# Cutting queries and keys into bf16 parts with TensorE and ScalarE, and the output bias as an identity product

**Profiler page.** How to read it: one execution, slowest core, us unless ns; L and a number is a source line. 1 busy time by engine, 2 the same in 40 slices (tenths; PEclk the granted TensorE clock), 3 DMA queues, 4 the chain that set the end, 5 groups by cost and what they waited for, 6 DMA issues and landing times.

```text
span 494.7 us, 12407 instructions
## 1 busy us (share of the span) xinstructions
PE 448.5 (91%) x4464; PEld 223.0 (45%) x4464; DVE 434.7 (88%) x1123; ACT 388.9 (79%) x731; POOL 210.5 (43%) x435
## 2 busy tenths in 40 slices
PE   1989369889999999999999999999999999999485
PEld 1344032345454454554555545545555544443252
DVE  4877865997999999999999999999999899757965
ACT  1865224568999999999999999999999778799152
POOL 6930038794635435373443635544354522210020
PEclk9979655658999999999999999999999999999958
DMA  4002899979988896988989798798979720000002
GB/s 135 1 0 81 218 295 359 359 236 362 317 267 256 252 349 222 301 284 249 280 258 341 223 301 278 236 285 262 335 231 285 228 76 5 4 2 0 0 1 85
DMA packets 82069, 102.14 MB, mean 206 GB/s; under 512 B 4884, under 2 KB 77916, under 8 KB 82008
## 3 DMA queue, kind: packets, MB, share of 16 engines
q1 hardware_dynamic: 81216, 100.86, 65.5%
q10 hardware_dynamic: 792, 0.50, 0.4%
HBM read 61.52 MB, written 39.44 MB: 204 GB/s over the span
## 4 chain that ended last, share of the span: by engine, by line
PE 78%; DVE 11%; DMA 3%; issue 3%; POOL 3%; ACT 2%; SPq 0%; DVEq 0%; ACTq 0%; POOLq 0%
PE ps L1354 24%; PE ps L1340 14%; PE ps L1331 10%; PE ps L1314 10%; PE ps L1290 6%; PE ps L1222 4%; PE ps L1231 2%; DVE far_max L1096 2%; PE ps L1371 2%; PE ps L1198 2%; DVE bias L1006 1%; DVE norms L948 1%; PE ps L1240 1%; DMA bias<-in_x 1%; DMA q<-max_row 1%
## 5 line engine op out<-in xcount | busy, mean ns | idle before, releaser
L881 ACT ACTIVATE probs<-ps 128x512 f32<-128x512 f32 x512 | 266.9, 617 | 13.3 <-PE ps L1340 11.9
L1314 PE MATMUL ps<-k,q 48*128 48x512 bf16 (+3 forms) x704 | 181.1, 336 | 1.8 <-DVE near_max L1093 1.1
L1093 DVE CUSTOM_DVE_ANT_0 score_copy<-ps,bias 128x512 bf16<-128x512 f32 x256 | 166.4, 688 | 10.3 <-PE ps L1314 7.4
L1096 DVE TENSOR_REDUCE far_max<-ps 128x1 f32<-128x512 f32 x256 | 165.6, 683 | 5.8 <-PE ps L1314 5.8
L1354 PE MATMUL ps<-probs,v_all 128*32 128x512 f32 x1024 | 137.2, 608 | 1.5 <-ACT probs L881 1.5
L1340 PE MATMUL ps<-q,k 51*128 51x512 bf16 (+3 forms) x704 | 132.1, 322 | 0.3 <-ACT qe_stage L874 0.2
L1331 PE MATMUL ps<-ident,bias 64*128 64x64 f32 x1408 | 112.1, 228 | 0.2
L1331 PEld LDWEIGHTS ps<-ident,bias 64*128 64x128 f32 x1408 | 105.6, 140 | 14.6 <-ACT probs L881 7.2
L874 ACT COPY qe_stage<-ps 128x512 f32<-128x512 f32 x128 | 74.5, 592 | 29.6 <-PE ps L1290 23.8
L1314 PEld LDWEIGHTS ps<-k,q 48*128 48x128 bf16 x704 | 55.7, 95 | 34.5 <-DVE far_max L1096 15.0
L688 POOL TENSOR_SCALAR_AFFINE_SELECT bias<-bias 128x384 f32<-128x384 f32 (+1 forms) x64 | 37.1, 580 | 64.9 <-DMA bias<-qe_dram 64.8
(11 more groups left out here) (102 smaller groups left out, 377.8 us busy)
## 6 DMA issues: line engine op xcount, KB each, us to landing
bias<-qe_dram SPq DMA_DIRECT2D x64, 768.0 KB, 7.8
qe_dram<-qe_stage SPq DMA_DIRECT2D x64, 512.0 KB, 8.9
q<-q_rows SPq DMA_DIRECT2D x32, 192.0 KB, 8.2
k<-k_rows SPq DMA_DIRECT2D x28, 102.0 KB
bias<-in_x SPq DMA_DIRECT2D x2, 512.0 KB, 5.7
out<-bias SPq DMA_DIRECT2D x4, 256.0 KB, 2.5
q_rows<-bias SPq DMA_DIRECT2D x1, 768.0 KB, 3.6
q_rows<-late_rows SPq DMA_DIRECT2D x1, 768.0 KB, 11.3
```

The lines of the kernel that those rows point to most:

```text
L881: act.activation(probs[:, 4 * (n % 2) + t, :], ps[:, from_bank, :], ACT.Exp).then_inc(t_freed, 1)
L1093: dve.tensor_tensor_reduce(score_copy[:, t, :], ps[:, from_bank, :], bias[:, s, h, qt, :], 1.0, -3.0e38, ALU.add, ALU.max, near_max[:, par ...
L1096: dve.tensor_reduce(far_max[:, par, tile:tile + 1], ps[:, from_bank, :], AX_X, ALU.max).then_inc(s_freed, 1)
L1314: yield pe.matmul(out, q_set[rows, s, h, P * qt:P * qt + P], keys, start=True, stop=True)
```

**Old kernel.**

| what | before |
|---|---|
| median of 3 runs | 492.98 us |
| the profiled execution, and its span | 496.51 us, 494.7 us |
| busy share of TensorE, VectorE, ScalarE, GpSimd | 91%, 88%, 79%, 43% |
| chain that ended last, by engine | TensorE 78%, VectorE 11%, DMA 3%, GpSimd 3%, ScalarE 2% |
| TensorE busy in 50 to 60, 60 to 70, 70 to 80 us | 2.30, 6.12, 8.26 of 10 us |
| granted TensorE clock in the same stretches | 0.68, 0.50, 0.50 |
| VectorE busy in 80 to 90, 90 to 100 us | 7.35, 9.86 of 10 us |
| TensorE busy in 460 to 470, 470 to 480 us | 4.18, 8.57 of 10 us |
| granted TensorE clock in the same stretches | 1.00, 0.51 |

**Computes.**

```python
# x: (2, 1024, 128); H = 16 heads, G = 4 key groups, hd = 8; s, h, g of the FFN have M = 64 channels, 16 units each
x = x + 0.5 * ffn(layernorm(x))
x = x + attention(layernorm(x))
x = x + 0.5 * ffn(layernorm(x))

def ffn(x):
    s = x @ Win + bin_
    h = relu(s[..., None] * W1 + b1)
    g = einsum('btmh,mh->btm', h, W2) + b2
    return g @ Wout + bout

def attention(x):
    q = heads(x @ Wq.T) * (1.0 / hd) ** 0.5
    k, v = groups(x @ Wk.T), groups(x @ Wv.T)
    dist = clip(pos[None, :] - pos[:, None], -127, 127) + 127
    scores = einsum('bhqd,bhkd->bhqk', q, k) + einsum('bhqd,kqd->bhqk', q, E[dist])
    out = einsum('bhqk,bhkd->bhqd', softmax(scores), v)
    return out @ Wo.T
```

**Change tried.** ScalarE rounds each part straight from the PSUM bank that holds the projection, in halves of 512 columns, and TensorE subtracts the part from that bank by a product with minus the identity in bf16; then ScalarE rounds the rest. So it goes for both batches, and `split`, `cut`, `rests_of_parts` and `last_parts` are gone. The scale of the queries moves into their weights. The output bias becomes a product of the identity with bout that opens the accumulation of `widen`, and GpSimd's `x_biased_of` is gone. The prologue has a new order on TensorE, ScalarE, VectorE and GpSimd: the relus of batch 1 come in three groups, ScalarE issues the first load of queries, the layer norm of batch 1 is no longer broken by row maxima, and GpSimd's `fix(1, ...)` comes wholly behind `max_rests(0)`. The last FFN uses other PSUM banks.

```diff
+ACT_GOES = (0, 8, 11, 14)
+PE_GOES = [sum(j < PE_UNITS[1] for j in ACT_ORDER[1][:n]) for n in ACT_GOES]
...
         NORM_BANKS = ((0, 1), (4, 5), (0, 1), (1, 2), (5, 6), (0, 1))
         Q_BANKS, K_BANKS, V_BANK = ((2, 3), (4, 1)), ((0, 1), (2, 4)), (2, 1)
-        FFN_S, FFN_HIDDEN = (2, 6, 6, 2), (3, 7, 5, 3)
-        FFN_OUT = ((0, 1), (4, 1), (4, 6), (0, 1))
+        FFN_S, FFN_HIDDEN = (2, 6, 6, 2), (3, 7, 5, 5)
+        FFN_OUT = ((0, 1), (4, 1), (4, 6), (7, 3))
 
...
-            def x_biased_of(b, src):
-                bout_all = bout[:].rearrange("p (o d) -> p o d", o=1).broadcast_to([P, QT, D])
-                pool.tensor_tensor(x_biased[b], src, bout_all, ALU.add).then_inc(x_biased_ready, 1)
...
-            pool.wait_ge(bout_loaded, 16)
-            pool.tensor_scalar(bout[:], bout[:], 0.5, None, ALU.mult).then_inc(bout_halved, 1)
-            pool.wait_ge(bout_halved, 1)
-            for b in range(B):
-                pool.wait_ge(x_loaded[b], 16)
-                x_biased_of(b, x_in[b])
...
             for quarter in range(4):
+                keep_last(0, quarter)
+
+            pool.wait_ge(g_ready, 2)
+            pool.wait_ge(v_in_psum, 1)
+            for half in range(2):
+                clear_rest(1, half)
+            for quarter in range(4):
                 fix(0, quarter)
             for quarter in range(4):
                 keep_last(1, quarter)
-            pool.wait_ge(g_ready, 2)
-            pool.wait_ge(v_in_psum, 1)
-            pool.wait_ge(k_split_step, 4)
-            for half in range(2):
-                clear_rest(1, half)
-            rests_of_parts()
-            for quarter in range(2):
-                fix(1, quarter)
             for quarter in range(4):
                 keep_last(2, quarter)
             max_rests(0)
-            for quarter in range(2, 4):
+            for quarter in range(4):
                 fix(1, quarter)
             keep_last(3, 0)
-            last_parts()
             pool.wait_ge(x_new, 4)
             clear_rest(2, 0)
-            pool.wait_ge(q_rest_by_pool, 2)
-            pool.wait_ge(k_rest_by_pool, 2)
+            pool.wait_ge(v_in_psum, 2)
             clear_rest(2, 1)
...
-            def scale_q(b):
-                for c in range(2):
+            def part_of_q(b, i, c):
+
+                if i == 0:
                     act.wait_ge(q_in_psum, 2 * b + c + 1)
-                    act.mul(q32[b][:, c * BANK:(c + 1) * BANK], ps[:, Q_BANKS[b][c], :], (1.0 / HD) ** 0.5
-                            ).then_inc(q_scaled, 1)
-
-            def shift_k(b):
-                for c in range(2):
+                else:
+                    act.wait_ge(q_rests, 4 * b + 2 * (i - 1) + c + 1)
+                act.copy(q_split[b][:, i, c * BANK:(c + 1) * BANK], ps[:, Q_BANKS[b][c], :]).then_inc(q_parts, 1)
+
+            def part_of_k(b, i, c):
+
+                if i == 0:
                     act.wait_ge(k_in_psum, 2 * b + c + 1)
-                    act.activation(k32[b][:, c * BANK:(c + 1) * BANK], ps[0:2 * G * HD, K_BANKS[b][c], :], ACT.Identity,
-                                   bias=kshift[:, 0:1]).then_inc(k_shifted, 1)
-
-            def cut(i):
-
-                for parts, value, rest, done, rest_made in ((q_split, q32, q_rest, q_cut_by_act, q_rest_by_pool),
-                                                            (k_split, k32, k_rest, k_cut_by_act, k_rest_by_pool)):
-                    if i:
-                        act.wait_ge(rest_made, i)
-                    else:
-                        act.wait_ge(*((q_scaled, 4) if parts is q_split else (k_shifted, 4)))
-                    act.copy(parts[1][:, i, :], (value, rest)[i][1]).then_inc(done, 1)
+                else:
+                    act.wait_ge(k_rests, 4 * b + 2 * (i - 1) + c + 1)
+                act.activation(k_split[b][:, i, c * BANK:(c + 1) * BANK], ps[0:2 * G * HD, K_BANKS[b][c], :], ACT.Identity,
+                               bias=kshift[:, 0:1]).then_inc(k_parts, 1)
...
-            relus(1, ACT_ORDER[1][:ACT_FIRST])
+            def relus_of_go(i):
+                relus(1, ACT_ORDER[1][ACT_GOES[i]:ACT_GOES[i + 1]])
+
+            relus_of_go(0)
             xn_t_copy(2)
+            for i in range(3):
+                part_of_q(0, i, 0)
+                part_of_q(0, i, 1)
+            relus_of_go(1)
             act.wait_ge(e_loaded, 48)
-            scale_q(0)
-            shift_k(0)
-            relus(1, ACT_ORDER[1][ACT_FIRST:])
+            part_of_k(0, 0, 0)
+            part_of_k(0, 0, 1)
+            load_q(act, 0)
+            for i in (1, 2):
+                part_of_k(0, i, 0)
+                part_of_k(0, i, 1)
+            relus_of_go(2)
...
             xn_t_copy(3)
-            for j in range(8, Q_FIRST):
-                stage_qe(j)
-            scale_q(1)
-            shift_k(1)
-            cut(0)
+
+            part_of_q(1, 0, 0)
+            part_of_q(1, 0, 1)
+            stage_qe(8)
+            part_of_q(1, 1, 0)
+            stage_qe(9)
+            part_of_q(1, 1, 1)
+            stage_qe(10)
+            part_of_q(1, 2, 0)
+            stage_qe(11)
+            part_of_q(1, 2, 1)
+            part_of_k(1, 0, 0)
+            stage_qe(12)
+            part_of_k(1, 0, 1)
+            stage_qe(13)
+            part_of_k(1, 1, 0)
+            stage_qe(14)
+            part_of_k(1, 1, 1)
+            stage_qe(15)
+            part_of_k(1, 2, 0)
+            part_of_k(1, 2, 1)
...
-            def residual(r, dst):
-
-                b = r % B
-                dve.wait_ge(x_biased_ready, r + 1)
+            def residual(r, src, dst):
                 for c in range(2):
                     dve.wait_ge(y_in_psum, 2 * r + c + 1)
                     dve.scalar_tensor_tensor(out=flat(dst[:, 4 * c:4 * c + 4, :]), in0=ps[:, FFN_OUT[r][c], :], scalar=0.5,
-                                             in1=flat(x_biased[b][:, 4 * c:4 * c + 4, :]),
+                                             in1=flat(src[:, 4 * c:4 * c + 4, :]),
...
-            dve.wait_ge(q_scaled, 2)
-            split(q_split, q32, q_rest, q_split_step)
-            dve.wait_ge(k_shifted, 2)
-            dve.wait_ge(v_in_psum, 1)
-            split(k_split, k32, k_rest, k_split_step)
             hidden_sum(1)
             g_total(1)
...
-            residual(1, x1_of[1])
-            moments(3, x1_of[1])
-            for sc, t in FAR[:FAR_FIRST]:
-                score_max(sc, t)
-            normalised(3, x1_of[1])
+            residual(1, x_in[1], x1_of[1])
+            layer_norm(3, x1_of[1])
             xn_t_copy(3)
-            for sc, t in FAR[FAR_FIRST:]:
...
+            def out_bias(r):
+
+                pe.wait_ge(bout_loaded, 16)
+                for bank in FFN_OUT[r]:
+                    pe.matmul(ps[:, bank, :].rearrange("p (t d) -> p t d", d=D), ident[:],
+                              bout[:].rearrange("p (o d) -> p o d", o=1).broadcast_to([P, 4, D]),
+                              start=True, stop=False, skip_group_check=True)
+
             def widen(r):
-
                 b = r % B
                 pe.wait_ge(g_ready, r + 1)
                 for t in range(QT):
                     rows = slice(M * (t // 4), M * (t // 4) + M)
                     last = pe.matmul(ps[:, FFN_OUT[r][t // 4], P * (t % 4):P * (t % 4) + P],
-                                     g_t[b][rows, P * (t % 4):P * (t % 4) + P], wout[rows, :], start=True, stop=True)
+                                     g_t[b][rows, P * (t % 4):P * (t % 4) + P], wout[rows, :], start=False, stop=True,
+                                     skip_group_check=True)
...
+            def rest_of_q(b, i, c):
+
+                pe.wait_ge(minus16_ready, 1)
+                pe.wait_ge(q_parts, 6 * b + 2 * i + c + 1)
+                pe.matmul(ps[:, Q_BANKS[b][c], :], minus16[:], q_split[b][:, i, c * BANK:(c + 1) * BANK],
+                          start=False, stop=True, skip_group_check=True).then_inc(q_rests, 1)
+
+            def rest_of_k(b, i, c):
+                pe.wait_ge(minus16_ready, 1)
+                pe.wait_ge(k_parts, 6 * b + 2 * i + c + 1)
+                rows = slice(0, 2 * G * HD)
+                pe.matmul(ps[rows, K_BANKS[b][c], :], minus16[rows, rows], k_split[b][:, i, c * BANK:(c + 1) * BANK],
+                          start=False, stop=True, skip_group_check=True).then_inc(k_rests, 1)
+
             def project_v(b, some=range(QT)):
...
             bottleneck(0)
             transposes(1)
+            out_bias(0)
             hidden_sum(0, range(PE_UNITS[0]))
             bottleneck(1)
             pe.wait_ge(channels_loaded, 16)
             widen(0)
-            hidden_sum(1, range(PE_FIRST))
+            hidden_sum(1, range(PE_GOES[1]))
             transposes(2)
             project_q(0)
-            project_k(0)
+            rest_of_q(0, 0, 0)
+            rest_of_q(0, 0, 1)
+            project_k(0, [0])
+            rest_of_q(0, 1, 0)
+            project_k(0, [1])
```

(163 more changed lines are left out.)

25 lines of the change are left out of this document (3 added, 22 removed).

**Outcome.** New time over old: 1.0187, so slower.

The changed kernel takes 505.17 us (median of 4 runs, 501.07 to 510.81), the kernel before 493.33 us on the same chip: a ratio of 1.0187, 95% interval 1.0129 to 1.0246, slower. The profiled execution of the changed kernel took 502.11 us, with a span of 500.4 us against 494.7 us.

A forecast was written before the change was run, and what follows sets the result against it. The prediction took the 128 slots as unchanged, so only the first slot's start and the tail count: 493 us less 3 us for the start and 1 us for the tail gives 489 us, range 484.5 to 493.5 us.

The forecast's parts named there:

- the slots keep their pace: Between prologue and last FFN: the 128 slots are unchanged, so time moves with the first slot's start plus the tail.
- the query products of batch 0 start 3 us earlier: Prologue, first batch: ScalarE and TensorE take over VectorE's cuts in overlapping halves, bringing the query products 3 us earlier.
- the second residual and the layer norm behind it come some 5 us earlier: Prologue: VectorE sums batch 1's hidden units meanwhile and row maxima no longer break the layer norm; some 5 us earlier.
- the far maxima end about 4 us earlier: Prologue, batch 1: despite eight more products between far scores and chained roundings, far maxima end only about 4 us earlier.
- the late masks lose 1 to 2 us: Before the first slot: GpSimd's two 2.34 us fixes for unit 1 follow unit 0's maxima, losing about 1 to 2 us.
- GpSimd's two subtractions of 4.20 us: Prologue chain ahead of the first slot: GpSimd loses these two subtractions, 4.20 us, set against its later fixes.
- about 103.7 us was forecast: End of the prologue: the first slot starts near 103.7 us in place of 106.74 us, 3 us earlier.
- the bias products hold TensorE's clock in the tail, for 1 us: Last FFN: four bias products fill TensorE's idle time and should keep the clock up, saving 1 us.
- The forecast's sentence on how it could end slower: Prologue: batch 1's chained parts delay far scores on half-speed TensorE, late fixes add two 2.34 us turns; about 496 us; slower 0.17.

**Why the prediction was wrong.**

The main cause of the slowdown is the new order of work between 70 and 114 us: eight products that take parts of batch 1 off in PSUM stand between the far scores that VectorE waits for (5.4 us, by the run without them), and GpSimd's masks of unit 1 stand behind the maxima of unit 0 (2.9 us, by the run with these late masks alone). From the transposes of the third layer norm to the first exponents it took 44.5 us in the changed kernel (69.87 to 114.4 us) and 34.6 us before (73.08 to 107.7 us). Of the 9.9 us more, 3.5 us lie ahead of the first near maximum of unit 0 (17.9 against 14.4 us), 2.5 us between it and row_max, the end of these maxima (13.2 against 10.7 us), and 3.9 us between row_max and the first exponents (13.4 against 9.5 us).

These two causes are each shown by a run that changes one thing. The first: the eight products that take the parts of batch 1 off in PSUM, and ScalarE's roundings chained to them, were laid between the far scores that VectorE waited for. Without these eight products alone the kernel took 499.54 us in place of 505.17 us (ratios 1.0078 and 1.0187 to the kernel before, with intervals that narrowly do not touch, 1.0111 and 1.0129), 1.1% or 5.4 us, and the first near maximum came 14.9 us behind the transposes in place of 17.9 us. The second: GpSimd masks the bias of unit 1 only behind the maxima of unit 0. From row_max to the first exponents it is 13.4 or 13.5 us in all five traces with that order and 8.8 to 9.5 us in the traces with the old one, except 10.8 us where a DMA took over. Put into the kernel before alone, the late masks cost 2.9 us (498.29 against 495.43 us, ratio 1.0067, interval 1.0043 to 1.0091). Put back early in the changed kernel alone, they gave a ratio of 1.0129 (1.0056 to 1.0201), not distinguished from the changed kernel. With the second half of the first 16 query products laid ahead of the parts of batch 1, the kernel took 1.0170 of before with late masks and 1.0050 with early ones (496.88 us), and these intervals do not touch. That the two costs add up is not shown by a run that undoes only these two.

The 2.5 us between the first near maximum and row_max are seen in the trace alone: VectorE waited 1.26 and 1.07 us behind the two halves of the projection of the values, which took 1.84 us each at the half clock, against 1.01 us each before. Without the eight products 2.2 of these 2.5 us remain (12.9 us from the first near maximum to row_max, before 10.7 us), so they are a further part of the loss; no run changes them alone.

Point by point:

- That the slots keep their pace, so that only the start of the first slot and the tail count, was right: from the first exponents to the last it took 350.2 us before and 350.6 us after.
- That the query products of batch 0 start 3 us earlier was wrong: the first started at 59.14 us, before at 58.06 us, and at 55.36 us in the trace of the kernel before with only the masks late, whose code is the same up to there. The way to the projection of the queries got shorter, to 37.67 us from 42.63 us, or from 39.89 us in that second trace. Part of that is GpSimd's additions being gone: while the first of them ran before the change, an operation of VectorE of 0.43 us took 2.46 us; afterwards 0.43 us, and 0.43 us as well in the kernel before with only the output bias made a product. The Trainium skill (GPSIMD Engine Reference, Specifications) says that GpSimd shares its interfaces to SBUF with VectorE and that some operations of VectorE contend with it there; the trace agrees. But behind the projection ScalarE, with the load of the queries in its stream, stood until the parts were stored (3.48 us in the chain), then made four more parts of the keys (2.49 us), and only then the last hidden units; their sums took 5.46 us for three units on TensorE, and the bias product 1.87 us more, before the first query product. The forecast saw the one stream of ScalarE, but not that TensorE's work would queue behind it.
- That the second residual and the layer norm behind it come some 5 us earlier was too large: the transposes were done at 69.87 us in place of 73.08 us, 3.2 us, and 0.5 us ahead of the 70.38 us in that second trace.
- That the far maxima end about 4 us earlier is the step that failed most. They ended 0.3 us later: 17.9 us from the transposes to the first near maximum, against 14.4 us before. The forecast named the mechanism (more products between the far scores, roundings chained to them) and gave it about 1 us; it measured 3.5 us (3.0 us of them gone without the eight products). The near maxima behind, to which the forecast gave no term, lost 2.5 us more: VectorE waited 2.3 us for TensorE there, where it had not waited before. So row_max came 2.8 us later, not 4 us earlier.
- That the late masks lose 1 to 2 us was right in mechanism and mis-sized: they lost 3.9 us in the trace (gap 9.5 to 13.4 us). VectorE waited 3.6 us for the first mask, and then the second mask, TensorE and VectorE followed one another in the chain. That GpSimd's two subtractions of 4.20 us left the chain could pay little of this: before the change row_max ended on VectorE at 98.68 us, only 0.5 us ahead of GpSimd's first step on it at 99.16 us. In the changed kernel GpSimd waited for row_max (between 85.4 and 101.2 us it had only small copies). So the first transposed bias came at 113.49 us, where about 103.7 us was forecast.
- That the bias products hold TensorE's clock in the tail, for 1 us, was wrong: the bottleneck product took 1.95 us, before 1.98 us, and with only the output bias made a product, the kernel before took 495.97 us (ratio 1.0005, interval 0.9977 to 1.0033). The tail of the changed kernel is 1.4 us shorter in its trace (35.4 against 36.8 us); where that comes from was not isolated.
- The forecast's sentence on how it could end slower named both causes, the chained parts on a half-speed TensorE and the two turns of masks, with about 496 us. The measured time is well past that, and past the range's 493.5 us.

What stays open: the interleaving of query products and parts of batch 1 by itself. Undone alone it gave 503.31 us (1.0170), not distinguished from the change; together with the early masks it gave 1.0050, against 1.0129 with the early masks alone, but over intervals that overlap (1.0013 to 1.0086, and 1.0056 to 1.0201). It stays open too where the gain ahead of the transposes went: with both orders put back and the eight products left out, the kernel took 496.69 us, 1.0016 of before (0.9982 to 1.0049), and not less than before.

**What to carry to other kernels.**

Work that moves from an idle engine to one that paces the stretch is not free because each piece is short. Its place in the in-order stream counts: here eight short products in front of what the pacing engine waited for cost 1.1%. When work is reordered on an engine off the critical path, ask for each item who needs it next: 4.7 us of masks that ran unseen on GpSimd became a wait once they stood behind a result that their consumer was about to pass. And a gain of some microseconds at the start of a prologue is worth nothing until each later join (a load, a single stream, a small transfer) has been shown to move with it. Look, too, at a second trace of the same code before reading a shift of a few microseconds: here two traces differed by 2.7 us at the first projection.

**What was unexpected of the hardware.**

Being busy did not bring TensorE's clock back at once. Windows of the changed kernel, from the wait for the masks on (start and end, length; busy us and instructions of TensorE, weight loads, VectorE, ScalarE and GpSimd; granted clock; DMA share and GB/s):

```profile
104.00:108.00 4.00, 0.75 (x3) 0.23 (x4) 1.60 (x6) 0.59 (x1) 3.93 (x8) 0.50 1.09 385
108.00:112.00 4.00, 4.00 (x13) 0.91 (x10) 4.00 (x9) 1.17 (x2) 3.85 (x8) 0.50 0.23 74
112.00:116.00 4.00, 4.00 (x27) 2.38 (x26) 4.00 (x12) 2.16 (x5) 1.19 (x2) 0.50 0.55 155
116.00:120.00 4.00, 4.00 (x32) 1.87 (x29) 3.01 (x7) 3.14 (x7) 0.00 (x0) 0.50 0.91 228
120.00:124.00 4.00, 4.00 (x43) 2.31 (x41) 2.60 (x6) 2.64 (x5) 1.68 (x3) 0.71 1.05 384
124.00:128.00 4.00, 4.00 (x64) 2.52 (x63) 3.74 (x9) 3.85 (x9) 3.04 (x6) 1.00 1.07 394
```

The granted clock is 0.50, that is 1.2 GHz, in three stretches that the profile shows as busy for 4.00 of 4.00 us, and rises only behind 122 us (0.50 from 121 to 122 us, 1.00, that is 2.4 GHz, from 123 to 124 us). The Trainium skill (TensorE: Matmul & The Clock Gate, What's actually happening) says that the throttled state is the default and that activity releases it; the rise in the end agrees, the three busy stretches at 0.50 ahead of it show that a busy row of the profile alone does not tell when. Two runs show the same from the other side. Twelve additional products of 512 columns, laid on TensorE ahead of the transposes of the third layer norm, took 4.92 us at the half clock in the profiled execution (of 509.62 us), and the two products of the projection behind them still took 2.00 us. The bias products in the tail kept TensorE busy for 4.14 of 5 us at 1.00, and the clock was 0.64 in the next 5 us.
